# Routing tables of two expert layers in bf16, with another way to find the slots, two input tiles turned earlier and PSUM banks exchanged

## The chip, the cores and the metric

The kernel runs on one core of a Trainium2 chip. The metric is the device time of one execution in microseconds (us), as the median of several runs. Engines are named as in the profile: PE (TensorE), DVE (VectorE), ACT (ScalarE), POOL (GpSimd), SP (SyncE).

## The reference

Two layers work on x of 4 x 256 tokens with 256 features (1024 tokens, 8 tiles of 128). Each adds a gated branch in place of attention (a quantised expert in the first layer, an attention in the second) and then a gated mixture of experts. The change touches only the mixtures:

```python
# first layer: 8 experts, 2 chosen, hidden width 176, and a shared expert
gates = softmax(xf @ router_w.T); topv, topi = top_k(gates, 2)
masked = zeros.at[rows, topi].set(topv); masked = masked / (masked.sum(-1) + EPS)
routed = sum over e of (silu(xf @ wg[e]) * (xf @ wu[e]) @ wd[e]) * masked[:, e]
# second layer: 32 experts, 4 chosen, hidden width 128, clamped at 7, and a shared expert
scores = sqrt(softplus(flat @ router_w.T)); idx = top_k(scores + expert_bias, 4)
topv = take(scores, idx); probs = zeros.at[rows, idx].set(topv / topv.sum(-1))
out = sum over e of probs[:, e] * clamped_swiglu(flat, gate_w[e], up_w[e], down_w[e])
```

## The kernel before

All engines run instruction streams written out by hand, each in program order, and meet only at semaphores; there is no planner. `link` (L640) issues a DVE instruction and waits for its end; `tick` counts one without waiting. Helpers record one line for many uses: on PE L1142 is every transposition, L1145 nearly every matmul.

Both mixtures (F0 and F1) compute only the chosen experts. The token-choice pairs (F0 2048, F1 4096) are sorted by expert and packed into tiles of 128 rows (`packed`: 16 and 32). A "pair" is one expert on one packed tile; as an expert may end within a tile there are `packed + experts - 1` of them (23 and 63), and 8 more steps of a shared expert. The routing builds the tables for this:

- `choose` (L837, DVE): MAX8 and index search per tile, indices to fp32, one comparison with the expert numbers per choice into `chosen` (fp32, choice x tile x expert), summed over choices into a bf16 `mask`.
- `count_choices`, `tokens_before`, PE's `place_choices` (L1283 to L1300): matmuls of the mask with ones give counts per expert (8 of one column); a triangular matrix and ones give the tokens before each (8 matmuls); DVE keeps the counts (L862), then one fp32 matmul adds where each expert begins. The result, in bank 7, is each token's slot for each expert.
- DVE's `place_choices` (L864): slots times `chosen`, summed over experts, give the slot of each choice (`slot_f`), split into tile and position.
- `at_tiles` (L880) and `at_places` (L890): one-hot tables in bf16 from fp32 operands, in groups of 4 (`GROUP`), which PE's `rows_of` (L1312) multiplies into the token and choice of every packed row.
- `count_pairs`, `keep_rows` (tokens known: POOL may gather), `end_pairs`, `begin_pairs`, `spread_pairs` (four fp32 matmuls of one table each, L1333), `keep_pairs` (L941), which gives each pair its expert and tile and raises `pairs_known`.

In F0 these pieces stand in the front of the shared expert (`shared_front`, 16 steps on PE, ACT and DVE, L973 and L1345), one piece behind the DVE multiplication (L988) of a step, as `beside0` (L1070, L1461) says. In F1 they follow one another with nothing beside them.

The pair loop (`pairs`, on PE L1375, ACT L564, DVE L997) is a pipeline. In step i PE turns input tile i (gathered by POOL into a ring of 4) into banks 0 and 1, turns the hidden rows of pair i-4 into banks 4 and 5, does the up-projection of pair i-2 into banks 2 and 3 and the down-projection of pair i-5 into banks 6 and 7. ACT copies the turned tile (`t_xT_kept`), then from it the pair's tile (`t_xT`), at a place it reads from the pair table into registers (L363, eight at a time); it does Silu and copies the turned hidden rows. DVE clips (F1), multiplies, and adds results to the packed rows. Each engine first waits for `pairs_known`; PE in F1 then does ten matmuls on zeros (`keep_busy`, L1245), reads its register table and begins. In F0 banks 0 to 3 hold the shared expert's sums until DVE has added them (`x_done`), and PE's first up-projection waits for that. `keep_probs` (L958), the weight of each choice, stands on DVE ahead of the pair loop; in F0 a memset of padding (L1090) stands ahead of it, and PE waits for that (`hid_padded`).

## Time and profile before

| | us |
|---|---|
| median of 3 runs (lowest, highest) | 377.92 (377.61, 378.39) |
| execution profiled | 375.87 |
| its span, first to last instruction | 374.0 |
| PE busy | 294.7 |
| DVE busy | 252.6 |
| ACT busy | 169.7 |
| POOL busy | 109.9 |

The profile is of one execution. Busy time counts an engine's own work, not its waits. PE's granted clock over the whole span is a mean of 0.884, where 1.00 is 2.4 GHz and 0.50 is 1.2 GHz. F0's routing lies between 78 and 107 us, its pair loop to about 178; F1's routing between 206 and 241, its pair loop to about 358.

### The profile page before, as it was taken

To read this page: it belongs to the slowest core of one execution; us is meant where nothing else is said; L and a number is where in the kernel's file an instruction comes from. 1 tells how busy PE (TensorE), PEld (TensorE's weight loads), DVE (VectorE), ACT (ScalarE), POOL (GpSimd) and SP (SyncE) were. 2 spreads that over 40 slices of the span, in tenths; PEclk is the share of its full clock that TensorE was granted. 3 is DMA by queue.
4 is the path that set the end of the run, shared out by engine and by line. 5 is a ranking of instruction groups with operands and counts; after the bars stand their busy time and mean duration, and the time that the engine had idled before them with its cause. 6 is when DMAs were issued, how large, how long until landed. Compare 5 with 4: busy or idle time off the path is not lost.

```text
span 374.0 us, 6027 instructions
## 1 busy us (share of the span) xinstructions
PE 294.7 (79%) x1551; PEld 231.8 (62%) x1551; DVE 252.6 (68%) x817; ACT 169.7 (45%) x511; POOL 109.9 (29%) x123
## 2 busy tenths in 40 slices
PE   2984757779969999999689223499999999989930
PEld 1874546468846777779257222268888878868810
DVE  4889769846671333334987569647777787877887
ACT  2658537553324554433156400057677655544300
POOL 1110310200325424443122000456655036666300
PEclk9996658999987999999699655589999999999985
DMA  8791000298012111113992000112222012222392
GB/s 254 261 420 45 0 0 2 90 447 293 29 30 85 47 39 56 60 57 107 391 452 92 28 0 0 57 57 85 86 85 83 4 38 92 86 92 80 132 406 93
DMA packets 15311, 44.50 MB, mean 119 GB/s; under 512 B 3120, under 2 KB 9520, under 8 KB 14640
## 3 DMA queue, kind: packets, MB, share of 16 engines
q1 hardware_dynamic: 9200, 30.67, 21.4%
q0 software_dynamic: 4608, 12.59, 10.5%
q10 hardware_dynamic: 1472, 0.87, 0.9%
q8 instruction: 14, 0.23, 0.3%
q14 instruction: 17, 0.14, 0.1%
HBM read 34.68 MB, written 9.44 MB: 118 GB/s over the span
## 4 chain that ended last, share of the span: by engine, by line
PE 65%; DVE 25%; issue 3%; ACT 3%; DMA 2%; DVEq 0%; POOL 0%; ACTq 0%
PE bank L1145 53%; PE bank L1142 11%; DVE xr L1049 5%; DVE stats L680 2%; PE bank L1365 2%; DVE amq L705 2%; DMA space<-in_ctxt 2%; DVE space L893 1%; DVE space L749 1%; DVE space L756 1%; ACT ln L483 1%; DVE space L798 1%; DVE topi L844 1%; DVE space L816 1%; DVE space L854 1%
## 5 line engine op out<-in xcount | busy, mean ns | idle before, releaser
L1145 PE MATMUL bank<-space 128*128 (+5 forms) x682 | 168.6, 383 | 9.9 <-DVE space L893 8.2
L1145 PEld LDWEIGHTS bank<-space 128*128 128x128 f32 (+2 forms) x682 | 114.3, 184 | 36.2 <-DVE space L893 9.4
L445 POOL DMA_INDIRECT space<-ln_rows,token_i x48 | 45.6, 950 | 101.4 <-DVE token_i L908 58.2
L1009 DVE SCALAR_TENSOR_TENSOR space<-space,keep,bank 128x256 f32 x86 | 41.3, 480 | 41.6 <-PE bank L1145 35.1
L1142 PE MATMUL bank<-cst,space 128*128 128x128 f32 (+1 forms) x285 | 56.3, 288 | 15.2 <-DMA space<-in_ctxt 7.1
L452 POOL DMA_INDIRECT results<-space,result_i x48 | 46.7, 973 | 54.1 <-DVE space L1009 53.5
L1142 PEld LDWEIGHTS bank<-cst,space 128*128 128x128 f32 (+1 forms) x285 | 38.6, 148 | 28.8 <-issue 13.4
L580 ACT ACTIVATE space<-space 128x128 f32<-128x128 f32 x71 | 22.0, 310 | 44.9 <-DVE space L1034 44.9
L1034 DVE TENSOR_SCALAR space<-bank 128x256 f32<-128x256 f32 x71 | 30.1, 424 | 17.2 <-PE bank L1145 14.2
L602 ACT COPY space<-space 128x256 f32 x86 | 35.4, 412 | 0.2
L596 ACT COPY space<-bank 128x256 f32<-128x256 f32 x48 | 18.0, 377 | 38.6 <-PE bank L1142 38.4
L586 ACT COPY space<-bank 128x128 f32<-128x128 f32 (+1 forms) x86 | 24.6, 286 | 19.2 <-PE bank L1142 18.8
L1145 PE MATMUL bank<-space,lnT 128*128 128x256 f32 (+1 forms) x128 | 31.7, 371 | 0.0
L425 POOL TENSOR_TENSOR rstd<-var,expo 128x2 f32<-128x2 f32 x16 | 11.8, 739 | 53.1 <-DVE var L697 53.1
L483 ACT ACTIVATE ln<-xr,nmr,rstd 128x256 f32<-128x256 f32 x32 | 17.3, 594 | 17.3 <-DVE nmr L700 17.3
L1026 DVE SCALAR_TENSOR_TENSOR space<-space,own 128x128 f32<-128x128 f32 x63 | 21.9, 347 | 4.3 <-issue 2.5
L1145 PEld LDWEIGHTS bank<-space,lnT 128*128 128x128 f32 x128 | 21.5, 190 | 2.9
L1145 PE MATMUL bank<-zero 128*128 128x512 bf16 x52 | 17.6, 479 | 6.3 <-DVE var L697 3.4
L1049 DVE SCALAR_TENSOR_TENSOR xr<-space,prob,xr 128x256 f32<-128x256 f32 x48 | 19.4, 479 | 0.0
L512 ACT ACTIVATE space<-space,magic,qrc 128x256 f32<-128x256 f32 (+1 forms) x32 | 14.8, 536 | 9.9 <-DVE qrc L760 9.9
L580 ACT ACTIVATE space<-bank 128x176 f32<-128x176 f32 (+1 forms) x31 | 9.3, 300 | 13.9 <-PE bank L1145 12.8
L1026 DVE SCALAR_TENSOR_TENSOR space<-space,own,bank 128x176 f32<-128x176 f32 x23 | 9.0, 392 | 8.0 <-ACT space L580 5.6
(184 smaller groups left out, 340.7 us busy)
## 6 DMA issues: line engine op xcount, KB each, us to landing
space<-in_w SPq DMA_DIRECT2D x1, 6528.0 KB, 19.3
space<-in_w SPq DMA_DIRECT2D x1, 6144.0 KB, 18.8
space<-results SPq DMA_DIRECT2D x8, 512.0 KB, 6.7
space<-in_gu SPq DMA_DIRECT2D x1, 3520.0 KB, 11.5
ln_rows<-ln SPq DMA_DIRECT2D x8, 256.0 KB, 10.2
space<-results SPq DMA_DIRECT2D x8, 256.0 KB, 5.2
space<-in_dn0a SPq DMA_DIRECT2D x1, 1408.0 KB, 15.7
xr<-in_x SPq DMA_DIRECT2D x4, 256.0 KB, 5.9
```

Source lines behind the costliest of these rows:

```text
L445: nc.gpsimd.indirect_dma_start(xg[:, j % RING, :], None, ln_rows[f], bass.IndirectOffsetOnAxis(ap=token_i[:, j:j + 1], axis=0)).then_inc(i ...
L452: nc.gpsimd.indirect_dma_start(results[f], bass.IndirectOffsetOnAxis(ap=result_i[:, j:j + 1], axis=0), xy[:, D * j:D * j + D], None).then_ ...
L483: nc.scalar.activation(ln[:, t, :], xr[:, t, :], ACT.Identity, bias=nmr[:, t:t + 1], scale=rstd[:, t:t + 1]).then_inc(normed, 1)
L580: nc.scalar.activation(sil[:, s % 2, 0:hidden], src, ACT.Silu).then_inc(t_silu[f], 1)
L586: nc.scalar.copy(hT[:, s % 2, 0:F.h_chunks, :], bank[4 + s % 2][:, 0:P * F.h_chunks].rearrange("p (c s) -> p c s", c=F.h_chunks)).then_inc ...
L602: nc.scalar.copy(xT[:, s % 2, :, :].rearrange("p c s -> p (c s)"), xy[:, bass.ds(tiles[s] + D, D)]).then_inc(t_xT[f], 1)
L1009: nc.vector.scalar_tensor_tensor(out_tile, out_tile, keep[:, s:s + 1], bank[6 + s % 2][:, 0:D], ALU.mult, ALU.add).then_inc(t_y[f], 1)
L1026: nc.vector.scalar_tensor_tensor(hid[:, s % 2, 0:hidden], sil[:, s % 2, 0:hidden], own[:, s:s + 1], up, ALU.mult, ALU.mult).then_inc(t_h[f ...
L1034: nc.vector.tensor_scalar(clip[:, s % 2, :], bank[2 + s % 2][:, 0:2 * F.hidden], ALPHA, -ALPHA, ALU.min, ALU.max).then_inc(t_clip[f], 1)
L1049: ins = nc.vector.scalar_tensor_tensor(xr[:, t, :], yk[f][:, t, j, :], prob[:, j, t:t + 1], xr[:, t, :], ALU.mult, ALU.add)
L1142: return nc.tensor.transpose(dst, src, idn)
L1145: return nc.tensor.matmul(dst, lhsT, rhs, start=start, stop=stop)
```

## The change

- Tables that were compared and multiplied in fp32 are kept in bf16, with the tiles innermost: `upto_b` holds 0 to 127, each 8 times over (made by ACT at the start), `topb` the chosen indices, `tile_b` and `pos_b` tile and position.
- `choose` compares "expert above the chosen one" for all choices in one instruction, adds the choices, and takes the mask as the difference of neighbouring experts. The sum over tiles (`below_sum`), multiplied with ones, gives an expert's begin and end, so counts and the matmul on them go. PE's slots take nine bf16 matmuls, and three of one column give the spans.
- The slot of each choice is found by MAX8 over slots times mask, not by a product and a sum for each choice.
- `GROUP` is 8: one `at_places` per choice. PE reads `at_pos` with a step of eight elements.
- The four tables of pairs are spread by one matmul. `pairs_known` is raised twice, for the expert table and for the tile table, ahead of the rest of `keep_pairs`.
- PE turns two input tiles (`EARLY`), and ACT keeps them, before either waits for the pair table; in F1 the matmuls on zeros come before that wait too. ACT reads its register table after the two copies.
- Up-projections go to banks 4 and 5, turned hidden rows to banks 2 and 3; the wait for all of `x_done` moves from the first up-projection to the first turn of hidden rows.
- `keep_probs` is cut into pieces, one in every second step of the pair loop. In F0 the pieces of the routing stand behind other steps, and the padding behind step 7.
- ACT loads the Silu table ahead in both layers.

Of the rewritten routing functions only the new lines stand below.

```diff
-GROUP = 4
+EARLY = 2
+GROUP = 8
...
+        spans_bank = [bank[7 - f][:, 3 * P:3 * P + 3] for f in range(2)]
+        ends_bank = bank[7][:, 2 * P:2 * P + 2]
...
+            act.wait_ge(in_c, 16)
+            act.wait_ge(consts_ready, 1)
+            nc.scalar.activation(upto_b[:], iota.unsqueeze(2).to_broadcast([P, P, GROUP]), ACT.Identity,
+                                 bias=ones_f[:, 0:1]).then_inc(upto_ready, 1)
...
+            def keep_tile(F, i):
+                act.wait_ge(t_xT_psum[F.f], i + 1)
+                nc.scalar.copy(xy[:, D * (i + 1):D * (i + 2)], bank[i % 2][:, 0:D]).then_inc(t_xT_kept[F.f], 1)
+
             def pairs(F):
                 f, steps = F.f, F.pairs + NT
-                act.wait_ge(pairs_known, f + 1)
+                for i in range(EARLY):
+                    keep_tile(F, i)
+                act.wait_ge(pairs_known, 2 * f + 2)
                 tiles = load_tiles(mybir.EngineType.Activation, F, 0)
-                for i in range(steps + 4):
+                for i in range(1, steps + 4):
...
+                            src = bank[4 + s % 2][:, 0:hidden]
...
+            nc.scalar.preload_act_table(ACT.Silu)
...
+                link(nc.vector.tensor_copy(topb[:, 0:k, :], topi[:, :, 0:k].rearrange("p t k -> p k t")))
+                n = e * NT
+                upto = upto_b[:, 0:e, :].rearrange("p e t -> p (e t)")
+                above = above_flat[:, 0:k * n].rearrange("p (k e t) -> p k e t", k=k, e=e)
+                link(nc.vector.tensor_tensor(above, upto_b[:, 0:e, :].unsqueeze(1).to_broadcast([P, k, e, NT]),
+                                             topb[:, 0:k, :].unsqueeze(2).to_broadcast([P, k, e, NT]), ALU.is_gt))
+                halves = above_flat
+                if k == 4:
+                    link(nc.vector.tensor_tensor(above2_flat[:, 0:2 * n], above_flat[:, 0:2 * n], above_flat[:, 2 * n:4 * n],
+                                                 ALU.add))
+                    halves = above2_flat
+                rows = below.rearrange("p e t -> p (e t)")
+                nc.vector.memset(rows[:, 0:NT], 0.0)
+                link(nc.vector.tensor_tensor(rows[:, NT:NT + n], halves[:, 0:n], halves[:, n:2 * n], ALU.add))
+                nc.vector.tensor_tensor(mask_flat[:, 0:n], rows[:, NT:NT + n], rows[:, 0:n], ALU.subtract).then_inc(mask_ready, 1)
+                with nc.allow_low_precision(reason="sums of at most 32 ones are exact"):
+                    nc.vector.tensor_reduce(below_sum[:, 0:e + 1], below[:, 0:e + 1, :], AX_X, ALU.add).then_inc(below_ready, 1)
...
+            def place_choices(F):
+
+                e, k, f = F.n, F.chosen, F.f
+                masked = masked_flat[:, 0:NT * e].rearrange("p (t e) -> p t e", t=NT)
+                dve.wait_ge(slots_ready[f], 1)
+                link(nc.vector.scalar_tensor_tensor(masked.rearrange("p t e -> p e t"),
+                                                    row_bank[:, 0:NT * e].rearrange("p (e t) -> p e t", t=NT), P + 1.0,
+                                                    mask_flat[:, 0:NT * e].rearrange("p (e t) -> p e t", t=NT),
+                                                    ALU.add, ALU.mult))
+                for t in range(NT):
+                    ins = nc.vector.max(slot_max[:, t, :], masked[:, t, :])
                 link(ins)
+
+            def find_places(F):
+
+                k = F.chosen
+                sf, st = slot_f[:, 0:k, :], slot_tile[:, 0:k, :]
+                nc.vector.tensor_copy(sf, slot_max[:, :, 0:k].rearrange("p t k -> p k t"))
+                link(nc.vector.tensor_scalar(st, slot_max[:, :, 0:k].rearrange("p t k -> p k t"), 1.0 / P,
+                                             -(3 * P + 1) / (2.0 * P), ALU.mult, ALU.add))
+                link(nc.vector.tensor_scalar(st, st, MAGIC, MAGIC - 1.0, ALU.add, ALU.subtract))
+                nc.vector.tensor_copy(tile_b[:, 0:k, :], st)
+                link(nc.vector.scalar_tensor_tensor(pos_b[:, 0:k, :], st, -float(P), sf, ALU.mult, ALU.add))
 
             def at_tiles(F):
+                k, m = F.chosen, F.packed
+                n = k * NT
+                one = at_one_flat[:, 0:m * n].rearrange("p (m k t) -> p m k t", m=m, k=k)
+                both = at_tile_flat[:, 0:2 * m * n].rearrange("p (v m i) -> p v m i", v=2, m=m)
+                link(nc.vector.tensor_tensor(one, upto_b[:, 0:m, :].unsqueeze(2).to_broadcast([P, m, k, NT]),
+                                             tile_b[:, 0:k, :].unsqueeze(1).to_broadcast([P, m, k, NT]), ALU.is_equal))
+                ones = at_one_flat[:, 0:m * n].rearrange("p (m i) -> p m i", m=m)
+                nc.vector.tensor_scalar(both[:, 0], ones, place_in_tile, None, ALU.mult)
+                nc.vector.tensor_tensor(both[:, 1], ones, choice_b[:, 0:n].unsqueeze(1).to_broadcast([P, m, n]), ALU.mult)
 
             def at_places(F, g):
 
+                nc.vector.tensor_tensor(at_pos[:, g], upto_b[:], pos_b[:, g:g + 1, :].to_broadcast([P, P, NT]),
+                                        ALU.is_equal).then_inc(at_ready[F.f], 1)
...
+                spans = spans_bank[F.f][0:e, :]
+                begin, n, tile = exp_at[0:e, :], exp_n[0:e, :], exp_tile[0:e, :]
+                dve.wait_ge(spans_ready[F.f], 1)
+                link(nc.vector.scalar_tensor_tensor(tile, spans, 1.0 / P, floors[0:e, :], ALU.mult, ALU.add))
+                nc.vector.tensor_copy(begin, spans[:, 0:1])
                 link(nc.vector.tensor_scalar(tile, tile, MAGIC, MAGIC, ALU.add, ALU.subtract))
+                nc.vector.tensor_tensor(n, spans[:, 1:2], begin, ALU.subtract)
+                link(nc.vector.tensor_tensor(exp_pairs[0:e, :], tile[:, 2:3], tile[:, 0:1], ALU.subtract))
                 last = tick(nc.vector.tensor_tensor(exp_step[0:e, :], tile[:, 1:2], tile[:, 0:1], ALU.subtract))
+                nc.vector.scalar_tensor_tensor(exp_pairs[0:e, :], n, 1.0, exp_pairs[0:e, :], ALU.min, ALU.mult
+                                               ).then_inc(exp_pairs_ready, 1)
...
+                link(nc.vector.tensor_copy(end, ends_bank[0:e, :]))
...
+                nc.vector.tensor_scalar(pair_expert[0:1, 0:m], table[0][0:1, :], float(F.n - 1), float(STRIDE[f]), ALU.min,
+                                        ALU.mult).then_inc(pairs_known, 1)
+                nc.vector.tensor_scalar(pair_tile[0:1, 0:m], tile[0:1, :], float(D), None, ALU.mult).then_inc(pairs_known, 1)
...
+                def choice(j):
+                    link(nc.vector.tensor_tensor(part, masked, slot_max[:, :, j:j + 1].to_broadcast([P, NT, e]),
+                                                 ALU.is_equal))
+                    yield
+                    link(nc.vector.tensor_tensor(part, part, score[:, :, 0:e], ALU.mult))
+                    yield
+                    link(nc.vector.tensor_reduce(prob[:, j, :], part, AX_X, ALU.add))
+                    yield
+
                 for j in range(k):
+                    yield from choice(j)
...
-                dve.wait_ge(pairs_known, f + 1)
+                probs = keep_probs(F, g)
+                dve.wait_ge(pairs_known, 2 * f + 2)
...
+                    if i >= 8 and i % 2 == 0:
+                        next(probs, None)
...
             def beside0(i):
 
                 if i == 1:
-                    keep_counts(F0)
+                    place_choices(F0)
+                if i == 2:
+                    count_pairs(F0)
+                    find_places(F0)
                 if i == 3:
-                    place_choices(F0)
-                if i == 4:
                     at_tiles(F0)
-                if 5 <= i < 5 + F0.packed // GROUP:
-                    at_places(F0, i - 5)
-                if i == 9:
-                    count_pairs(F0)
+                if i in (3, 4):
+                    at_places(F0, i - 3)
+                if i == 6:
+                    keep_rows(F0)
+                if i == 7:
+                    nc.vector.memset(hid[:, :, F0.hidden:], 0.0).then_inc(hid_padded, 1)
+                if i == 8:
+                    begin_pairs(F0)
                 if i == 10:
-                    keep_rows(F0)
-                if i == 13:
-                    begin_pairs(F0)
-                if i == 15:
                     keep_pairs(F0)
 
             shared_front(F0, 2, beside0)
-            nc.vector.memset(hid[:, :, F0.hidden:], 0.0).then_inc(hid_padded, 1)
-            keep_probs(F0, 2)
...
+                mm(row_bank[:, 0:NT * e], before[:], mask_flat[:, 0:NT * e], True, False)
+                for t in range(NT - 1):
+                    mm(slots[:, :, t + 1:], onesb[:], mask[:, :, t:t + 1].to_broadcast([P, e, NT - 1 - t]), False, False)
+                pe.wait_ge(below_ready, f + 1)
+                ins = mm(slots, onesb[:], below_sum[:, 0:e].unsqueeze(2).to_broadcast([P, e, NT]), False, True)
+                if f:
+                    ins.then_inc(slots_psum, 1)
+                for v, first in enumerate((0, 1, 1)):
+                    ins = mm(spans_bank[f][0:e, v:v + 1], below_sum[:, first:first + e], onesb[:, 0:1])
+                ins.then_inc(spans_ready[f], 1)
...
-                if GROUP * g + GROUP == m:
+                    i = NT * g + t
+                    ins = mm(rows, at_pos[:, g, :, t], both[:, :, :, i], i == 0, i == n - 1)
...
-                for v in range(4):
-                    ins = mm(row_bank[:, v * m:v * m + m], ones_f[0:e, :],
-                             begun[0:e, v, 0:m])
-                ins.then_inc(pairs_psum, 1)
+                mm(row_bank[:, 0:4 * m], ones_f[0:e, :], begun[0:e, 0:4 * m]).then_inc(pairs_psum, 1)
...
-                pe.wait_ge(pairs_known, f + 1)
-
                 def load_experts(first):
                     return load_table(mybir.EngineType.PE, pair_expert, F, first, 0, (F.n - 1) * STRIDE[f])
+
+                def turn_tile(i):
+                    after(pe, t_xT_kept[f], i - 1)
+                    pe.wait_ge(in_xg[f][i % RING], 16 * (i // RING) + 16)
+                    for c in range(DC):
+                        ins = turn(bank[i % 2][:, P * c:P * c + P], xg[:, i % RING, P * c:P * c + P], ident)
+                    ins.then_inc(t_xT_psum[f], 1)
 
                 if f:
                     keep_busy(WARM_TILES)
                 else:
                     pe.wait_ge(x_done, X_DONE(f, 1) - NT // 2)
+                for i in range(EARLY):
+                    turn_tile(i)
+                pe.wait_ge(pairs_known, 2 * f + 1)
                 experts = load_experts(0)
-                for i in range(steps + 5):
-                    if i < F.packed:
-
-                        after(pe, t_xT_kept[f], i - 1)
-                        pe.wait_ge(in_xg[f][i % RING], 16 * (i // RING) + 16)
-                        for c in range(DC):
-                            ins = turn(bank[i % 2][:, P * c:P * c + P], xg[:, i % RING, P * c:P * c + P], ident)
-                        ins.then_inc(t_xT_psum[f], 1)
+                for i in range(2, steps + 5):
+                    if EARLY <= i < F.packed:
+                        turn_tile(i)
                     s = i - 4
                     if 0 <= s < F.pairs:
 
                         after(pe, t_hT[f], s - 1)
                         pe.wait_ge(t_h[f], s + 1)
+                        if s == 0 and not f:
+
+                            pe.wait_ge(x_done, X_DONE(f, 1))
                         for c in range(F.h_chunks):
-                            ins = turn(bank[4 + s % 2][:, P * c:P * c + P], hid[:, s % 2, P * c:P * c + P], ident)
+                            ins = turn(bank[2 + s % 2][:, P * c:P * c + P], hid[:, s % 2, P * c:P * c + P], ident)
```

## Rows read from the trace of the kernel before

**Rows 1.** The page, chain that ended last: shares of the span by engine.
```profile
PE 65%; DVE 25%; issue 3%; ACT 3%; DMA 2%; DVEq 0%; POOL 0%; ACTq 0%
```

**Rows 2.** Busy time in stretches: start:end, length, engines (instructions), clock, DMA, GB/s.
```profile
82.70:107.90 25.20, 24.82 (x150) 20.45 (x150) 15.10 (x66) 8.12 (x30) 4.02 (x4) 1.00 0.44 159
...
207.90:247.30 39.40, 13.53 (x78) 7.99 (x79) 28.70 (x99) 3.30 (x10) 4.72 (x5) 0.52 0.05 14
254.00:298.00 44.00, 44.00 (x243) 38.22 (x242) 31.95 (x82) 30.47 (x108) 20.63 (x22) 1.00 0.24 70
...
109.00:111.00 2.00, 0.75 (x4) 0.71 (x4) 1.79 (x10) 0.06 (x1) 0.00 (x0) 0.60 0.00 0
```

**Rows 3.** Timeline of PE, 105 to 119: start, us, instruction, idle before and its releaser.
```profile
105.05 1.07 PE L1145 MATMUL bank<-begun,ones_f 8*128 8x23 f32 x8
...
110.25 1.81 PE L1142 MATMUL bank<-cst,space 128*128 128x128 f32 x6 [2.33 <-DVE space L1090]
112.18 2.71 PE L1145 MATMUL bank<-space 128*128 x4
...
117.29 1.35 PE L1145 MATMUL bank<-space 128*128 x4
...
118.91 2.21 PE L1145 MATMUL bank<-space 128*128 x8
```

**Rows 4.** Timeline of DVE in the second routing, 213 to 234.
```profile
213.58 0.84 DVE L841 MAX8 top<-space 128x8 f32<-128x32 f32 x8
...
215.88 0.19 DVE L846 CAST topf<-topi 128x64 f32<-128x64 uint32 x1
...
217.58 1.89 DVE L854 TENSOR_REDUCE space<-space 128x256 bf16<-128x1024 f32 x1
...
222.41 1.22 DVE L870 TENSOR_TENSOR space<-space,bank 128x1024 f32<-128x1024 f32 x1 [2.27 <-PE bank L1145]
...
226.84 0.49 DVE L887 TENSOR_SCALAR space<-space,cst 128x1024 bf16<-128x1024 bf16 x1
...
228.38 4.90 DVE L893 TENSOR_TENSOR space<-cst,slot_pos 128x512 bf16<-128x512 f32 x8
233.19 0.14 DVE L916 TENSOR_TENSOR exp_at<-exp_at,exp_n 32x1 f32<-32x1 f32 x1
```

**Rows 5.** Timeline of PE in the second routing, 219 to 248.
```profile
219.89 0.40 PE L1145 MATMUL bank<-space,before 128*128 128x256 bf16 x1
...
220.97 1.22 PE L1145 MATMUL bank<-cst,exp_n 32*128 32x256 f32 x2
...
229.12 0.39 PE L1145 MATMUL bank<-space 128*128 128x64 bf16 x4 [6.74 <-DVE space L893]
...
237.46 1.96 PE L1145 MATMUL bank<-begun,ones_f 32*128 32x63 f32 x8 [1.36 <-DVE begun L939]
241.43 4.43 PE L1145 MATMUL bank<-zero 128*128 128x512 bf16 x10 [2.01 <-DVE own L956]
...
247.30 1.12 PE L1145 MATMUL bank<-space 128*128 x4 [0.22 <-ACT space L602]
```

**Rows 6.** Timeline of ACT at the start of the second pair loop.
```profile
246.22 0.65 ACT L596 COPY space<-bank 128x256 f32<-128x256 f32 x2 [34.57 <-PE bank L1142]
...
247.81 1.28 ACT L580 ACT_TABLE_LOAD   x1
```

**Rows 7.** Line L363 on ACT's queue, 240 to 248: count, min/median/max ns.
```profile
L363 ACTq TENSOR_LOAD <-pair_tile x1: 547/547/547, 241.3 to 241.3; - x1
```

**Rows 8.** Timeline of DVE in the first front, one step.
```profile
100.39 0.29 DVE L988 TENSOR_TENSOR space<-space,bank 128x128 f32<-128x128 f32 x1 [1.12 <-ACT space L555]
```

**Rows 9.** Timeline of DVE in the second pair loop, one step.
```profile
269.07 0.42 DVE L1034 TENSOR_SCALAR space<-bank 128x256 f32<-128x256 f32 x1 [0.34 <-PE bank L1145]
```

**Rows 10.** Waits: who waited for whom, us in total, times, longest.
```profile
PE bank L1142 <- DMA space<-in_ctxt: 7.1, 1, 7.1
```

188 lines of the change are left out of this document (65 added, 123 removed).

## The prediction

> **What bounds the kernel now.** I read the page's chain first, then stretches, then the timelines around the routing. The chain that ended last is mostly PE, with a quarter on DVE [rows 1]; which stage gives which is seen in the stretches [rows 2]. In the first FFN's front (82.7 to 107.9) and in the second FFN's pair loop (254 to 298) PE is busy 98 to 100% at full clock. From 207.9 to 247.3 (the second routing) PE works 13.5 of 39.4 us, DVE 28.7, at a granted clock of 0.52. So that stage is a chain of small dependent DVE instructions with short PE visits, and nothing lies beside it: what leaves it leaves the end time. A second hole is the seam between the first front and the first pair loop: PE is idle for 2.33 before 110.25, waiting for the write of L1090 on DVE (so its last front matmul ended at 107.92), turns tiles and starts the first up-projection at 112.18 [rows 3]. In that hole the clock falls to half (mean 0.60 in 109 to 111, so the full 2.4 GHz ends there) [rows 2], and the same four up-projection matmuls cost 2.71 at 112.18 against 1.35 at 117.29 [rows 3].
>
> The execution profiled took 375.87 us, 1.87 around its span of 374.0. The sum is made against that; the median of the timed runs, 377.92, lies 2.05 above it, and I carry that offset over.
>
> **Second routing, in order** [rows 4] (DVE) and [rows 5] (PE). Prices: 1024 fp32 elements on DVE 1.22 (L870); 256 elements 0.42 (L1034 in [rows 9]); tiny ones 0.19 (L846) plus 0.04 to the next linked one. No row shows a two-tensor DVE instruction with all operands bf16. Its ends are L887 (1024, bf16 in and out, one tensor: 0.49) and the fp32 1.22. L887 is the nearest in type, and only the second tensor is new; I take 0.65 for 1024, 0.40 for 512, 0.29 for 256, with 0.04 to a linked successor and 0.07 less where nothing waits.
>
> a) Choosing, from 215.88 to the mask at 219.47: 3.59. After: cast 0.23, `is_gt` 0.69, add of halves 0.44, memset 0.08, add 0.33, subtract 0.29 = 2.06, gain 1.5 (ends 1.8 and 0.4). The sum over tiles (`below_sum`) ends while PE does its first eight matmuls.
> b) PE's slots, 219.47 to 222.41: 2.94. After: 0.14 to start, 1.08 for the same eight (219.89 to 220.97), 0.40 for one more of 256 bf16 columns (the L1145 at 219.89) = 1.62; the wait for the kept counts and the fp32 matmul of 1.22 go. Gain 1.3. The three spans matmuls run behind it.
> c) and d) 222.41 to the first `at_places` at 228.38: 5.97. After: masked slots 0.46, eight MAX8 0.88 (213.58), five tiny ones 0.85, `is_equal` 0.69, two more tables 0.40 and 0.58 = 3.86, gain 2.1 (ends 2.5 and 1.0).
> e) `at_places`: eight of 512 take 4.81 (228.38 to 233.19). Four of 1024 at 0.58 = 2.3, gain 2.5. Ends 0.2 and 3.0, the latter held by PE's eight small matmuls per group (0.39 for four, L1145 at 229.12, so about 0.65).
> f) 233.19 to PE's spread at 237.46: two links fewer in the counts (0.3), one subtract (0.19) for two more tiny matmuls (0.1): gain 0.4.
> g) Spread: eight instructions 1.96. One matmul of 252 fp32 columns is the x2 of 1.22 at 220.97: gain 0.75.
> h) From the spread's end (239.42) to the warm-up at 241.43: 2.0. The warm-up and two turns no longer stand behind the pair table, so all of it goes.
> i) From 241.43 to the first up-projection at 247.30: 5.87. Warm-up 4.43 stays. Then ACT keeps tiles 0 and 1 (from 0.57 after the turn, 0.65 for both [rows 6]), and its table load (0.547 [rows 7]) now comes after them, where the wait for the table used to hide it; copy 0.42. About 2.1 to 2.2, so 6.6: a loss of 0.7. Queued behind ACT's two keeps are that load and the first xT copy, and for that copy waits PE's up-projection. PE's own load lies under the warm-up, and the wait on the table's first part that stands ahead of it is met by then.
> j) The Silu table load, 1.28 at 247.81 [rows 6], goes to ACT's idle time behind the root. It held back the first Silu and the copies of tile 2 behind it, while PE had other work: 0.5 (0.2 to 1.2).
>
> Sum 1.5 + 1.3 + 2.1 + 2.5 + 0.4 + 0.75 + 2.0 - 0.7 + 0.5 = **10.3**. Ends: at fp32 prices 1.1 + 1.1 + 2.3 less, so 5.8; at L887's prices and j at 1.2, 12.2. The gathers follow the token table, about 7.5 us earlier like everything else; the fifth still waits for tile 0's turn, as before.
>
> **First FFN.** Front: PE-bound, so PE's own work counts. The spread there is eight instructions, 1.07 [rows 3], and becomes two of 92 columns, which I put at 0.35 (a fourth is 0.27): 0.7. Eight small matmuls fewer at 0.05 to 0.1: 0.5. Against it: the choice table is one link longer before PE's first turn, 0.2. DVE has 1.12 idle in a step [rows 8]; counts and places (2.0) in step 2, tables and first places (1.3) in step 3 overrun that by 0.9 and 0.2, which the double buffers (nearly a step) take; I allow 0.2. Gain 0.8 (-0.3 to 1.2; the low end with fp32 prices on DVE).
> Seam, 107.91 to 112.18 = 4.27: `hid_padded` and the pair table are ready long before, and with the banks exchanged the up-projection no longer waits for the sums of tiles 4 to 7 (that wait moves to the first turn of `hid`, some 5 us later). What is late next is ACT: turn 0.35, two keeps 0.65, load 0.6 to 0.75 of which some 0.1 overlaps, copy 0.42: 2.05. Gain 2.2 (1.7 to 2.5).
> Clock: the hole shrinks to about 1 us of PE idle and I expect no fall; from 112.18 to the third up-projection at 117.29 were 5.1, at full clock two steps of 1.62 (117.29 to 118.91): gain 1.8, or nothing.
> Sum **4.8**.
>
> **Costed at nothing.** The constant table on ACT at the start (1024 elements, at most four keeps of 0.33): PE sits until 7.1 us for the context's DMA [rows 10], ACT's next work follows that; uncovered it would be 1.3. `keep_probs` (15 pieces in the second FFN, one per two pairs, up to 0.46 each): DVE idles 0.34 per pair waiting for PE [rows 9], 0.68 per two; uncovered it would be 15 x 0.46 = 6.9, wholly only if every piece met a late `hid`. Tile turns ahead: PE did as many turns before its first up-projection already. No DMA issue changes its queue or its place in it.
>
> **Strided stationary reads.** PE reads `at_pos` by contiguous runs now, four matmuls in 0.39 [rows 5]; after, neighbouring columns lie eight bf16 apart. The Trainium skill (SBUF — State Buffer, "Door 1: The DMA port swizzle", the note on "cachelines") says that accesses run at full rate while they hit the same 16-byte line again and pay for every new line; eight bf16 are one line, so by it each of the 48 loads would be slower. No row here shows such a read.
>
> **Rivals.**
> 1) Strided reads cost. At the price of an fp32 spread piece (1.96 / 8 = 0.245 [rows 5]) a group of eight takes 2.0; four of them 8.0 against the 3.0 that DVE gives (three more groups and the counts): 5.0 lost in the second routing, in the first front 16 x 0.08 = 1.3. Time 377.92 - 15.1 + 6.3 = 369.1; half of it, 366. For: nothing of the kind runs now. Against: the reads are of two bytes and the work is small.
> 2) bf16 two-tensor instructions run at the fp32 price: 4.5 less in the second routing, 1.0 in the front: 368.3. For: L893, bf16 out with fp32 in, runs at 4.81 / 8 = 0.60 per 512, the fp32 price. Against: L887.
> 3) The clock falls at the seam all the same (1.8) or the second pair loop starts cold, since PE now idles about 1 us more between warm-up and up-projection (half of 2.5 us): 364.6 to 366. For: it fell in the present hole. Against: the hole halves, and the first loop's rise came within 5 us of its first up-projection.
> 4) Slower than before: the same strided reads so dear that PE holds both routings. 15.1 is used up when 6 groups of eight cost 6g = 15.1 + 3.0 + 0.75, so g = 3.1 us, 0.39 a matmul, four times today's 0.10. Time over 378. Against: no PE load in these rows takes that long.
> 5) The tables are rebuilt but the pair loops stall on DVE's inserted pieces: half of 6.9, 366.3. Against: the idle in [rows 9].
>
> **How the numbers follow.** Likeliest: 377.92 - 10.3 - 4.8 = **362.8**, own range 361 to 364.5, chance 0.52. Rival 1: 0.16, rival 2: 0.11, rivals 3 and 5 together 0.18, rival 4 0.03. The low end is the upper ends, 12.2 + 5.5 gained: 360.2; the high end takes in rivals 1 and 2: 369.2. Faster by over 0.2% (0.76 us, about what can be told from no change): 0.95; within it 0.02, which is rival 4 just short of its point; slower 0.03.
>
> **What would show it.** The mask some 1.5 us after the cast's end; `at_places` near 0.6 apiece; PE's groups of eight under 0.8; warm-up directly behind the spread; no ACT table load near the second first Silu; at the seam a first up-projection about 2 us after the front's end at clock 1.00. Wrong would be: DVE at 1.1 per 1024, PE's groups of eight ending after the counts, a late first hT in either loop, or pair steps longer than 1.62.

## The result, and the profile after

The changed kernel takes 363.73 us (median of 4 runs, 362.88 to 364.92) against 378.15 for the kernel before in the same comparison (4 runs, 377.61 to 378.39): ratio 0.9623, 95% interval 0.9592 to 0.9653. 362.8 was predicted. The execution profiled took 362.88, with a span of 361.1 and a mean granted clock of 0.896; it lies 0.85 under its median, that of before lay 2.3 under its own. So the profiles differ by 13.0 and the medians by 14.4, and the steps below are judged by the profiles.

The chain that ended last, beside [rows 1], and busy time in three stretches, beside [rows 2]: the second routing up to the first up-projection, the first seam, and the part of the second pair loop that lies as far behind its first up-projection (6.70 us) as 254 to 298 did.

```profile
PE 70%; DVE 22%; issue 3%; ACT 2%; DMA 2%; DVEq 0%; ACTq 0%; POOL 0%
```
```profile
208.60:233.40 24.80, 12.32 (x67) 7.76 (x67) 15.69 (x83) 1.19 (x4) 4.81 (x5) 0.54 0.08 21
...
107.50:112.20 4.70, 3.67 (x18) 2.26 (x16) 1.55 (x4) 2.53 (x8) 3.28 (x4) 1.00 0.25 66
...
240.10:284.10 44.00, 44.00 (x242) 37.87 (x241) 35.84 (x96) 30.41 (x107) 20.39 (x22) 1.00 0.24 70
```

DVE's share of the chain fell from 25 to 22%. The clock in the seam is 1.00 where it was 0.60. In this part of the loop PE is busy throughout both times, with 242 matmuls where it ran 243, while DVE's work rose from 31.95 to 35.84: PE all but kept its pace here, and what the loop lost (below) lies mostly behind it.

PE's timeline at the first seam, beside [rows 3]:

```profile
107.35 0.60 PE L1189 MATMUL bank<-cst,space 128*128 128x128 f32 x4
108.20 0.44 PE L1189 MATMUL bank<-cst,space 128*128 128x128 f32 x2 [0.24 <-ACT space L581]
109.42 1.45 PE L1192 MATMUL bank<-space 128*128 x4 [0.79 <-ACT space L621]
...
110.92 1.35 PE L1192 MATMUL bank<-space 128*128 x4
```

The 2.33 us of waiting for DVE are gone; what is late next is ACT (0.24 and 0.79), and the first four up-projection matmuls take 1.45, not 2.71.

DVE's timeline in the second routing, beside [rows 4], then PE's, beside [rows 5]:

```profile
211.15 0.69 DVE L874 TENSOR_TENSOR space<-upto_b,topb 128x1024 bf16<-128x1024 bf16 x1
211.88 0.42 DVE L878 TENSOR_TENSOR space<-space 128x512 bf16<-128x512 bf16 x1
...
214.58 0.59 DVE L893 SCALAR_TENSOR_TENSOR space<-bank,space 128x256 f32<-128x256 f32 x1 [1.28 <-PE bank L1192]
...
218.66 2.49 DVE L926 TENSOR_TENSOR space<-upto_b,pos_b 128x1024 bf16<-128x1024 bf16 x4
...
223.36 0.19 DVE L935 TENSOR_SCALAR row_f<-bank 128x32 f32<-128x32 f32 x1 [1.14 <-PE bank L1192]
```
```profile
219.40 3.85 PE L1192 MATMUL bank<-space 128*128 128x64 bf16 x32 [4.69 <-DVE space L926]
...
226.06 1.20 PE L1192 MATMUL bank<-begun,ones_f 32*128 32x252 f32 x2 [1.18 <-DVE begun L972]
227.20 4.45 PE L1192 MATMUL bank<-zero 128*128 128x512 bf16 x10
...
233.40 1.13 PE L1192 MATMUL bank<-space 128*128 x4 [0.57 <-ACT space L621]
```

Four at_places take 2.49 (eight took 4.90), but PE's 32 small matmuls need 3.85 in one piece, and DVE, which used to find the sums ready, now waits 1.14 for them. The warm-up stands directly behind the spread.

Where the time went, by starts of rows in the two timelines (us). A "hidden tile" is DVE's product of gate and up-projection for one pair (L1026 before, L1073 after); the second loop has 63.

| stretch | before | after | gain | predicted |
|---|---|---|---|---|
| first MAX8 of the first routing to the front's end | 28.26 | 28.08 | 0.18 | 0.8 |
| front's end to the first up-projection | 4.26 | 1.90 | 2.36 | 2.2 |
| first to third up-projection | 5.11 | 3.12 | 1.99 | 1.8 |
| third up-projection to the second routing's first MAX8 | 96.29 | 96.09 | 0.20 | 0 |
| that MAX8 to the first up-projection (a to i) | 33.72 | 24.77 | 8.95 | 9.8 |
| first up-projection to the first hidden tile (j) | 2.15 | 1.97 | 0.18 | 0.5 |
| first to 63rd hidden tile of the second loop | 96.03 | 97.15 | -1.12 | 0 |

With 0.22 ahead of the first MAX8, where only the new constant table was added, these are 13.0; those 0.22 mean little, as that MAX8 comes at 78.62 to 79.82 in the profiles of the changed kernel and the runs below. Three rows call for a cause: the place rows within the routing (step f), the pair loop, and the front.

### The profile page after: what moved, and what is told of

Its sections match the earlier page's. It is cut to its first block, busy times and chain, and to the rows that moved or that the text cites. A ratio compares the mean times of both kernels' runs of the same rounds, so it can differ in the third digit from the quotient of the medians.

```text
span 361.1 us, 5998 instructions
## 1 busy us (share of the span) xinstructions
PE 292.7 (81%) x1527; PEld 230.6 (64%) x1527; DVE 246.4 (68%) x837; ACT 171.2 (47%) x512; POOL 110.1 (30%) x123
## 4 chain that ended last, share of the span: by engine, by line
PE 70%; DVE 22%; issue 3%; ACT 2%; DMA 2%; DVEq 0%; ACTq 0%; POOL 0%
PE bank L1192 56%; PE bank L1189 11%; DVE xr L1098 5%; PE bank L1397 2%; DVE amq L729 2%; DMA space<-in_ctxt 2%; DVE stats L704 2%; DVE space L773 1%; DVE space L780 1%; DVE space L822 1%; DVE topi L868 1%; DVE space L840 1%; ACT ln L498 1%; DVE space L794 1%; DVE mv L714 1%
## 5 line engine op out<-in xcount | busy, mean ns | idle before, releaser
L1056 DVE SCALAR_TENSOR_TENSOR space<-space,keep,bank 128x256 f32 x86 | 41.3, 480 | 40.3 <-PE bank L1192 24.4
L1189 PE MATMUL bank<-cst,space 128*128 128x128 f32 (+1 forms) x285 | 54.7, 282 | 12.0 <-DMA space<-in_ctxt 7.2
L1081 DVE TENSOR_SCALAR space<-bank 128x256 f32<-128x256 f32 x71 | 30.2, 426 | 15.2 <-PE bank L1192 12.6
L1192 PE MATMUL bank<-space,lnT 128*128 128x256 f32 (+1 forms) x128 | 32.7, 381 | 0.0
L1073 DVE SCALAR_TENSOR_TENSOR space<-space,own 128x128 f32<-128x128 f32 x63 | 22.0, 350 | 4.2 <-issue 2.2
L1192 PEld LDWEIGHTS bank<-space,lnT 128*128 128x128 f32 x128 | 22.4, 198 | 3.5
L1192 PEld LDWEIGHTS bank<-zero 128*128 128x128 bf16 x52 | 5.9, 122 | 12.3 <-issue 5.6
```

Source lines behind the costliest of these rows:

```text
L1056: nc.vector.scalar_tensor_tensor(out_tile, out_tile, keep[:, s:s + 1], bank[6 + s % 2][:, 0:D], ALU.mult, ALU.add).then_inc(t_y[f], 1)
L1073: nc.vector.scalar_tensor_tensor(hid[:, s % 2, 0:hidden], sil[:, s % 2, 0:hidden], own[:, s:s + 1], up, ALU.mult, ALU.mult).then_inc(t_h[f ...
L1081: nc.vector.tensor_scalar(clip[:, s % 2, :], bank[4 + s % 2][:, 0:2 * F.hidden], ALPHA, -ALPHA, ALU.min, ALU.max).then_inc(t_clip[f], 1)
L1189: return nc.tensor.transpose(dst, src, idn)
L1192: return nc.tensor.matmul(dst, lhsT, rhs, start=start, stop=stop)
```

## Experiments

All times are from four runs or more per kernel, each beside the kernel before on the same chip; medians of before lay between 376.4 and 377.4 in them, so ratios are compared.

### Why the place rows are late

Either operand of the 32 matmuls is now gathered in steps: the stationary one (at_pos, steps of 8 elements, 16 bytes) and the moving one (the table of tiles and choices, steps of 32 elements, 64 bytes).

**Stationary operand in runs** (stationary_runs):

```diff
-        at_pos = later(F1.chosen, P, NT, dt=BF16)
+        at_pos = later(F1.chosen, NT, P, dt=BF16)
...
-                nc.vector.tensor_tensor(at_pos[:, g], upto_b[:], ...
+                nc.vector.tensor_tensor(at_pos[:, g].rearrange("p t c -> p c t"), upto_b[:], ...
...
-                    ins = mm(rows, at_pos[:, g, :, t], both[:, :, :, i], ...
+                    ins = mm(rows, at_pos[:, g, t, :], both[:, :, :, i], ...
```

> The position table at_pos lies as [choice, tile, position], so PE's stationary operand is read in a contiguous run of 128, and DVE writes it in steps of 128 elements instead. Theory A (the late place rows of the second routing come from the stationary operand's steps of eight elements): the 32 weight loads, 3.60 us in one piece after the change (0.11 each), go back to the 0.06 each that the kernel before shows (four in 0.24); PE then waits for DVE between the groups, its last group ends some 0.8 us behind the last at_places, and the 1.14 us wait of keep_rows for PE falls to 0.3 or less. Theory B (it is the moving operand, which is now gathered in steps of 32 elements): the loads and the wait stay as they are here. Theory C (32 small matmuls at half clock simply take that long): also unchanged, here and with the moving operand in runs. Price on DVE: at_places took 2.49 for four; the masked slots, written with steps, took 0.59 for 256 where 0.46 was expected, so 0.13 more per 256 or 0.5 more per 1024 as an estimate: at_places then 4.4 and the kernel 0.9 us slower than the changed kernel although PE is faster. Without that price it is 1.1 us faster.

**The same with contiguous writes** (stationary_runs_flat): a row of 128 column numbers against each position, repeated 128 times.

```diff
-                nc.vector.tensor_tensor(at_pos[:, g], upto_b[:], pos_b[:, g:g + 1, :].to_broadcast([P, P, NT]), ...
+                nc.vector.tensor_tensor(at_pos[:, g], upto_r[:].unsqueeze(1).to_broadcast([P, NT, P]),
+                                        pos_b[:, g, :].unsqueeze(2).to_broadcast([P, NT, P]), ...
```

> As before for PE (contiguous stationary operand), but DVE also writes contiguous runs: it compares a row of 128 bf16 column numbers, repeated for each tile, with one position repeated 128 times. Theory A expects the weight loads at 0.06 each and no wait of keep_rows for PE, B and C expect the loads at 0.11. For DVE's price there are two ways: it depends on the type alone (all bf16), then at_places stays at 0.62 each and the kernel is 1.1 us faster than the changed one; or it depends on the innermost step, and the position that is repeated along the innermost dimension brings the fp32 price, 1.22 each, so that at_places takes 4.9 and the kernel is about 1.3 us slower than the changed one.

**Moving operand in runs** (moving_runs): in both functions that use the table,

```diff
-  both = at_tile_flat[...].rearrange("p (v m i) -> p v m i", v=2, m=m)
+  both = at_tile_flat[...].rearrange("p (i v m) -> p v m i", v=2, m=m)
```

> Only the moving operand is changed: the table of tiles and choices lies as [choice and tile, value, packed tile], so that each matmul reads 64 contiguous elements, and DVE writes the two halves in steps. Theory A (stationary operand) expects the 32 weight loads and matmuls at 3.60 and 3.85 us as after the change and the 1.14 us wait of keep_rows; theory B (moving operand) expects both near 2.0 in work and the wait below 0.3; theory C expects no change. DVE's two writes of the table (0.7 together after the change) may cost up to 0.5 each more, so the whole kernel is 0 to 1 us slower than the changed one under A and C.

**Positions in fp32** (places_fp32):

```diff
-        pos_b = sb("pos_b", [P, F1.chosen, NT], BF16)
+        pos_b = sb("pos_b", [P, F1.chosen, NT])
```

> One operand of at_places, the positions, is fp32 again (the other and the result stay bf16). Theory A (the gain at at_places, 2.40 us, comes from all operands being bf16): each of the four in the second routing rises from 0.62 towards the fp32 price of 1.22 for 1024 elements, at_places to 4.9, of which 1.1 us was PE's lag behind DVE and now disappears under it: the kernel is 1.3 to 1.5 us slower than the changed one there, and up to 0.5 more in the first front. Theory B (the gain comes from fewer, larger instructions): at_places stays at 0.62 each and the time does not move.

**Moving operand in steps of 8** (moving_steps8), tried after the four above: DVE's innermost run stays eight long, PE steps 16 bytes.

```diff
-  one = at_one_flat[...].rearrange("p (m k t) -> p m k t", m=m, k=k)
+  one = at_one_flat[...].rearrange("p (k m t) -> p k m t", m=m, k=k)
...
-  ins = mm(rows, at_pos[:, g, :, t], both[:, :, :, i], ...
+  ins = mm(rows, at_pos[:, g, :, t], both[:, :, g, :, t], ...
```

> The table of tiles and choices is laid as [value, choice, packed tile, tile], so DVE still works in runs of eight and PE's moving operand lies in steps of 8 elements (16 bytes), not of 32 (64 bytes). Theory A (the price of the moving operand grows with the step): the 32 weight loads in the second routing take 2.4 to 2.7 us, near the 2.38 of the run with contiguous moving elements, DVE's three table instructions stay at 0.69, 0.49 and 0.69, the wait of keep_rows falls from 1.14 to under 0.3, and the spread of the pair table begins 16.4 to 16.6 us behind the first MAX8 instead of 17.43; the kernel 0.9 us faster than the changed one. Theory B (any step costs the same): 3.6 us for the loads and 17.4 us, no gain.

Measured in the second routing, where the clock is 0.50. "Spread" is the start of PE's spread of the pair table, counted from this routing's first MAX8. The loads of the changed kernel were one row of 32, 3.60.

| kernel | stationary, moving in steps of | loads per eight | at_places, four | spread | time, ratio |
|---|---|---|---|---|---|
| changed | 16, 64 bytes | 0.90 | 2.49 | 17.43 | 363.73, 0.9623 |
| stationary_runs | runs, 64 | 0.78 | 18.32 | 32.28 | 384.86, 1.0241 |
| stationary_runs_flat | runs, 64 | 0.78 | 4.63 | 18.57 | 364.22, 0.9678 |
| moving_runs | 16, runs | 0.60 | 2.70 | 22.20 | 369.62, 0.9816 |
| places_fp32 | 16, 64 | 0.86 | 4.62 | 18.64 | 364.35, 0.9683 |
| moving_steps8 | 16, 16 | 0.96 | 2.49 | 17.69 | 364.58, 0.9658 |

PE's weight loads in the run with the moving operand in runs, and one group of the run with the stationary one in runs:

```profile
226.73 2.38 PEld L1192 LDWEIGHTS bank<-space 128*128 128x128 bf16 x32 [10.65 <-DVE space L926]
```
```profile
220.62 0.78 PEld L1195 LDWEIGHTS bank<-space 128*128 128x128 bf16 x8 [5.30 <-DVE space L928]
```

The first is 0.60 per eight, and even that is DVE's pace (an at_places each 0.6 to 0.7), the second 0.78: it is mostly the moving operand. Between two kernels that differ in the stationary operand alone (stationary_runs_flat and places_fp32) a group differs by 0.08. So theory B of the first run (the moving operand) holds in the main (at least 0.30 per eight, against 0.08 for the stationary one), and theory C (half clock alone) falls. Theory A of moving_steps8, that smaller steps would be cheaper, was wrong: 16-byte steps of the moving operand cost as much as 64-byte steps or more (4.10 for the 32 matmuls, the wait 1.40).

But neither cure pays, as DVE has to write what PE reads. The table written in steps of 128 bytes, from the run with the moving operand in runs:

```profile
219.11 2.51 DVE L921 TENSOR_SCALAR space<-space,cst 128x1024 bf16<-128x1024 bf16 x1
221.22 4.94 DVE L922 TENSOR_TENSOR space<-space,choice_b 128x1024 bf16<-128x1024 bf16 x1
```

They took 0.49 and 0.69 in the changed kernel. In steps of 256 bytes an at_places took 4.82 (median of six) where 0.69 stood; I had estimated 0.5 more per 1024 from the masked slots and found 4.1. The Trainium skill (SBUF — State Buffer, "Door 1: The DMA port swizzle", the note on "cachelines") lets consecutive accesses run at full rate within a 16-byte line and charges each new line. The trace agrees in direction, and in the indifference between 16 and 64 bytes too, as either step takes a new line each time; the size of the price is another for each reader and writer: 0.08 ns for a stationary column (0.08 us in eight loads of 128), at least 0.6 ns for a moving one (0.30 in eight matmuls of 64), 4 ns for an element that DVE writes from two tensors, 2 from one.

The other two rows price the bf16 form itself:

```profile
219.30 4.62 DVE L926 TENSOR_TENSOR space<-upto_b,pos_b 128x1024 bf16<-128x1024 bf16 x4
```

One fp32 operand makes each of the four 1.22 again (0.69 in the changed kernel), and so does a bf16 position repeated along the innermost dimension. The Trainium skill (VectorE: DVE Perf Modes, "What auto-detection actually checks") gives the double rate if every tensor is 16-bit with a step of one; both runs agree, 1.22 against 0.69. On the path this costs 1.14 to 1.21 of the 2.1 that DVE loses, a little under the 1.3 to 1.5 expected, because PE's lag of 1.14 falls to 0.15 to 0.21: with bf16 in place, PE is the bound of this step.

### The seam and its clock

The write of zeros goes back behind the front's last additions (seam_hole); in a second kernel PE works on zeros in the hole (seam_hole_busy).

```diff
-                if i == 7:
-                    nc.vector.memset(hid[:, :, F0.hidden:], 0.0).then_inc(hid_padded, 1)
...
             shared_front(F0, 2, beside0)
+            nc.vector.memset(hid[:, :, F0.hidden:], 0.0).then_inc(hid_padded, 1)
...
+            keep_busy(9)          # in the second kernel alone
             pe.wait_ge(hid_padded, 1)
```

> The write of zeros behind the first experts' hidden columns goes back behind DVE's last additions of the first front, so PE again waits for it ahead of the tile turns; banks, early turns and all else stay. Theory A (this wait made the hole and the hole made the clock fall): PE idles some 2.3 us after the front, the first up-projection comes 2.2 to 2.4 us later than in the changed kernel, takes 2.7 instead of 1.45 for its four matmuls, and by the third up-projection the delay is 4.2 to 4.4; the kernel is about 4.2 us slower than the changed one. Theory B (the second FFN stage behind it, or the gathers, take the delay up): the delay at the third up-projection is there but the last step of the first pair loop is not later by more than 1 us. Theory C (the exchanged banks alone keep the clock up): the delay is 2.3 at both up-projections and the granted clock stays 1.00.

> The same hole, but PE runs nine matmuls of 512 columns on zeros in it (about 0.21 us each at full clock, 1.9 in all) ahead of the wait. Theory A: the granted clock stays at 1.00, the first up-projection is again 2.2 to 2.5 us late but the third no more than that, so that against the run with the bare hole some 1.9 us come back: that is the clock's share. Theory C: no difference from the bare hole.

PE's timeline with the bare hole, then with the zeros:

```profile
108.61 0.70 PE L1396 MATMUL bank<-space 128*128 128x256 f32 x2 [0.36 <-ACT space L577]
110.45 0.66 PE L1188 MATMUL bank<-cst,space 128*128 128x128 f32 x4 [1.15 <-DVE space L1138]
...
112.58 2.71 PE L1191 MATMUL bank<-space 128*128 x4 [0.68 <-ACT space L621]
...
115.51 2.55 PE L1191 MATMUL bank<-space 128*128 x4
```
```profile
107.98 1.89 PE L1191 MATMUL bank<-zero 128*128 128x512 bf16 x8
...
111.77 1.45 PE L1191 MATMUL bank<-space 128*128 x4 [0.78 <-ACT space L621]
```

The hole is 1.15 here, not 2.3, and the first up-projection only 1.37 later behind the front's end (109.31 to 112.58 is 3.27, against 1.90). Yet the clock falls (0.65 from 111 to 113, 0.50 from 113 to 117), as it did in [rows 2], and counted from the front's end the first hidden tile is 2.64 and the last of the loop 4.24 later than in the changed kernel. With zeros in the hole the first up-projection is 1.95 late (the first tile turn comes 1.78 behind the front's end, 0.64 later than with the bare hole, as the zeros outlast the wait) and the last hidden tile no more than 1.95: the clock alone is 2.3 us net, and 4.24 - 1.37 = 2.9 of the bare hole. Theory A holds in kind, C falls; nothing behind took the delay up, so B falls. The medians (367.85 and 365.17, ratios 0.9720 and 0.9679) go the same way, though the runs with the bare hole lie between 364.49 and 369.42 and the one profiled, 369.11, is near their top.

The hole is not the only way to such a fall. In the profile of moving_steps8, whose edit doesn't touch the seam and whose PE waits there (0.24 and 0.79) are those of the changed kernel, the clock fell too, to 0.50 from 111 to 114:

```profile
110.56 2.61 PE L1192 MATMUL bank<-space 128*128 x4 [0.79 <-ACT space L621]
```

From the first to the third up-projection it took 4.81, not 3.12. So of eleven profiles with the hole closed one shows the fall, of two with the bare hole (the kernel before and this run) both: closing it makes the fall rarer and doesn't rule it out. Why it came in that one stays open.

### The pieces in the pair loop, and ACT's table

> Ten of the 15 pieces that work out the probabilities in the second FFN run at once ahead of its pair loop, in the 5.07 us in which DVE waits there for the first up-projection; the loop keeps the last five. Theory A (the pieces slowed the loop: the lead over the kernel before shrank by 1.1 us in it): ten pieces at about 0.42 take 4.2 to 4.6 us and fit, the loop is 0.7 us shorter (ten of fifteen), the kernel 0.2% faster than the changed one. Theory B (the loop lost its 1.1 us to something else, the gathers or ACT's order): the loop is as long as in the changed kernel, the time the same within 0.1%. If the pieces take more than 5.07 us the first clip is late and the run is slower by the rest.

```diff
                 probs = keep_probs(F, g)
+                for _ in range(10 if f else 0):
+                    next(probs)
```

One such piece in the changed kernel's loop stands between a clip (L1081) and the next sum (L1056), and the idle time of [rows 9] ahead of the next clip is gone:

```profile
243.56 0.43 DVE L1081 TENSOR_SCALAR space<-bank 128x256 f32<-128x256 f32 x1 [0.34 <-PE bank L1192]
243.90 0.42 DVE L1001 TENSOR_TENSOR space<-space,slot_max 128x256 f32<-128x256 f32 x1
244.46 0.48 DVE L1056 SCALAR_TENSOR_TENSOR space<-space,keep,bank 128x256 f32 x1
```

With ten of the fifteen ahead the loop (first to 63rd hidden tile) takes 96.11, against 97.15 in the changed kernel, 97.13 to 97.63 in eight other runs with all pieces inside, and 96.03 before. Theory A holds, and here more than in proportion: ten pieces gave all back. In the three later versions with ten pieces ahead the loop takes 96.42 to 96.63, so about half to two thirds came back there.

PE's steps show where the pieces hurt. From 240.54 to 282.90, with the first twelve (0.42 each), PE's steps take 42.36, where the same steps took 42.06 before (254.68 to 296.74): 0.30 in all. From 282.90 to 292.51, with the last three (0.23 to 0.42 each), six steps take 9.61, where they took 8.93 (296.74 to 305.67) before and 8.94 with ten pieces ahead: 0.68. In these later steps no input tile is turned any more, PE's steps took 1.41 to 1.61 before and not 1.62, and DVE mostly had no wait left to fill. Such a step before, and one with a piece after:

```profile
302.48 0.42 DVE L1034 TENSOR_SCALAR space<-bank 128x256 f32<-128x256 f32 x1
303.02 0.48 DVE L1009 SCALAR_TENSOR_TENSOR space<-space,keep,bank 128x256 f32 x1
303.42 0.35 DVE L1026 SCALAR_TENSOR_TENSOR space<-space,own 128x128 f32<-128x128 f32 x1
303.89 0.43 DVE L1034 TENSOR_SCALAR space<-bank 128x256 f32<-128x256 f32 x1
```
```profile
283.01 0.20 DVE L1011 TENSOR_REDUCE rsum<-prob 128x8 f32<-128x32 f32 x1
283.24 0.17 DVE L1012 TENSOR_SCALAR rsum<-rsum 128x8 f32<-128x8 f32 x1
283.56 0.48 DVE L1056 SCALAR_TENSOR_TENSOR space<-space,keep,bank 128x256 f32 x1
```

With ten pieces ahead the last five run in the early, longer steps. The time is 362.78, ratio 0.9617 (0.9591 to 0.9644): 1.0 us is about what five rounds cannot tell here, so the loop's row decides, not the median.

> ACT reads its table of tile addresses ahead of the two early tile copies, not between them and the first copy into xT; in both FFNs the table is known by then. Theory A (the read stands in the chain of both seams): it runs while PE turns the tiles (first FFN) or works on zeros (second), so each first up-projection comes 0.3 to 0.5 us earlier, the kernel 0.6 to 1.0 us faster than the changed one. Theory B (the read was hidden, ACT waits for PE anyway): the same time. A third way: in the first FFN ACT still has the last hT copies of the front ahead of it, and the read comes too late to gain, so 0.3 to 0.5 us from the second FFN alone.

```diff
+                act.wait_ge(pairs_known, 2 * f + 2)
+                tiles = load_tiles(mybir.EngineType.Activation, F, 0)
                 for i in range(EARLY):
                     keep_tile(F, i)
-                act.wait_ge(pairs_known, 2 * f + 2)
-                tiles = load_tiles(mybir.EngineType.Activation, F, 0)
```

In the first seam the copy into xT now follows the two early copies at once, and PE's wait falls from 0.79:

```profile
108.77 1.45 PE L1192 MATMUL bank<-space 128*128 x4 [0.23 <-ACT space L621]
```

That is 1.34 behind the front's end, 0.56 sooner. In the second seam the last early copy to the up-projection is 0.44, not 0.79. Theory A by the rows; the time, 363.24, ratio 0.9636, doesn't show it.

### A version from these

Four edits together, those with zeros in the hole at the front's start, and a last version that spreads the pieces over DVE's waits and leaves the steps of 8 out.

> Four edits together: the moving operand in steps of 8; ACT's table of tile addresses read ahead of the early copies; ten of the 15 probability pieces ahead of the second pair loop; and in the second FFN the ten matmuls on zeros divided as four, tile turn, three, tile turn, three, so that ACT's copies run beside the last ones. From the profiles so far: 0.9 for the first, 0.55 in the first seam and 0.35 in the second for the second, 1.04 for the third (the loop 96.1 instead of 97.15), and for the fourth the 1.96 us from the first tile turn to the first up-projection, of which 0.5 are the turns themselves, so 1.0. Sum 3.8: about 360 us, ratio 0.953. Rival: the clock in the second FFN does not rise in the divided zeros; then the loop's first steps run at half clock and the fourth edit loses 1 us or more instead of gaining it: 362. Second rival: the earlier gathers run into DVE's pieces or POOL's queue, the loop longer than 96.1.

> As the four edits, and PE works on nine 512-column matmuls of zeros (1.9 us at full clock) in the hole of about 2.1 us that the first routing's choice leaves between the second and the first turn of the first front. In three of nine profiles the granted clock fell in or just behind that hole, in two of them late enough to cost the front 1.7 us (in one the front's second and third steps took 2.1 and 2.5 us instead of 1.5 and 1.4). Theory A: the clock stays up in every execution, the spread between runs narrows, the median 0 to 0.8 us under the four edits alone. Theory B (the clock falls for another reason): no change, or some 0.2 us slower where the zeros outlast the hole.

> The four edits again without the steps of 8 (which made the 32 matmuls 4.10 us long, not shorter) and with the zeros in the front's hole; the ten early probability pieces no longer stand in one block, which held the first clip in the run of the four edits (DVE was done with them 0.3 us before it, 2.0 us after the first up-projection began): two now stand in DVE's 1.14 us wait for the place rows, two in its 1.29 us wait for the pair table, six behind the table. Theory A (what bounded the four edits was the block of pieces): the spread begins at 17.4 us behind the first MAX8 as in the changed kernel, the first clip at 24.9 instead of 25.9 to 26.0, the loop is 96.1 to 96.4, and with 0.55 from the first seam the profile is 2.4 to 2.7 us shorter than that of the changed kernel: ratio 0.953 to 0.957. Rival: the pieces in the waits delay the rows behind them by their links, 0.2 to 0.4 each, and the gain at the first clip is gone: 0.960. Second rival: what the earlier start gains is lost again in the first steps of the loop, where the gathers (one per 1.25 us) or the clock hold PE: the first clip is early, but the last hidden tile is only the loop's 1.0 earlier.

```diff
             count_pairs(F1)
+            probs1 = keep_probs(F1, 3)
+            next(probs1)
+            next(probs1)
             keep_rows(F1)
             begin_pairs(F1)
+            next(probs1)
+            next(probs1)
             keep_pairs(F1)
-            pairs(F1, 3)
+            pairs(F1, 3, probs1, 6)    # six more ahead of its loop
...
                 for i in range(EARLY):          # this part in all three
+                    if f:
+                        keep_busy(WARM_TILES[i])    # (4, 3, 3)
                     turn_tile(i)
+                if f:
+                    keep_busy(WARM_TILES[EARLY])
...
+                    if i == 1:                  # shared_front, in the last two
+                        zb = zero[:].bitcast(BF16)
+                        for _ in range(9):
+                            mm(row_bank[:], zb[:, 0:P], zb)
```

The four edits gave 362.49, ratio 0.9622, no gain to be told. The first up-projection came 0.84 sooner behind the first MAX8 (23.93), but the first clip at 25.97 where it had been at 25.93: the block of ten pieces ran from 228.66 to 233.20, past that up-projection. With the zeros at the front's start it was 362.01, 0.9613. Four of the nine profiles read for it had a fall of the clock between 78 and 88 us, not three as I had put it (six of all fourteen, none of the last three versions, of which one has no zeros there); the spread between runs (361.46 to 363.89, against 361.50 to 364.22) did not narrow, so what those zeros are worth stays open.

The last version took 360.89 (5 runs), ratio 0.9586, interval 0.9559 to 0.9613. Its first clip comes 24.59 behind the first MAX8, its loop takes 96.50, its first front and seam 0.54 less: 2.5 in all, as theory A had it, though the loop is 0.1 longer than it allowed and the ratio just above its 0.953 to 0.957. Its span is 357.7, 3.4 under the changed kernel's, of which 0.8 arose ahead of the first routing, where nothing differs. It beats the kernel before; over the changed kernel the profile shows the gain, while the two intervals overlap from 0.9592 to 0.9613. DVE's two waits, now filled:

```profile
221.36 0.43 DVE L1004 TENSOR_TENSOR space<-space 128x256 f32<-128x256 f32 x1
222.00 0.19 DVE L935 TENSOR_SCALAR row_f<-bank 128x32 f32<-128x32 f32 x1 [0.22 <-PE bank L1199]
...
226.02 0.22 DVE L981 TENSOR_TENSOR tile_f<-cst,bank 128x63 f32<-128x63 f32 x1 [0.58 <-PE bank L1199]
...
231.86 0.42 DVE L1083 TENSOR_SCALAR space<-bank 128x256 f32<-128x256 f32 x1 [0.88 <-PE bank L1199]
```

## Why the prediction was right, and where it was wrong

**Second routing.** a) 1.56 for 1.5, b) 1.32 for 1.3, c, d) 1.89 for 2.1 (the masked slots took 0.59, not 0.46), e) 2.40 for 2.5, g) 0.76 for 0.75, h) 2.07 for 2.0. The bf16 price chosen between two distant rows, 0.65 for 1024, measured 0.69 alone and 0.62 in a row of four; rival 2 (the fp32 price) fell. i) cost 0.33, not 0.7.

**Step f failed**: a loss of 0.72 in place of a gain of 0.4. The failing term is the one under e, "PE's eight small matmuls per group ... about 0.65": a group took 0.96, PE's last group ended after the counts, which the prediction had named as a sign of being wrong, and DVE waited 1.14. Rival 1 came true for about a quarter of its price (1.1 here and 0.4 in the front, of 6.3), and mostly not by its reason: I had watched the stationary read, and the runs put most of it on the moving operand, whose layout the same diff changed and which the prediction never mentions. At 0.60 per group, as in the run with that operand in runs, DVE would have had the sums when it came for them, as it did there. Against f the loss is 1.1; i gave 0.4 of it back, and the routing in all is 0.85 short.

**"Costed at nothing" failed** for keep_probs: the loop lost 1.12. The idle time of 0.68 per two pairs was there in the steps that [rows 9] shows, and twelve pieces cost only 0.30 in them. But that row is from a step with a tile turn, and the last three pieces stand in steps without one, where PE is done sooner and DVE has next to no idle time: they cost 0.68. Rival 5 was this, at a third of its price.

**First FFN.** Seam (2.36 for 2.2) and clock (1.99 for 1.8) held in the profile, ACT being late next as forecast. Putting the hole back cost 1.37 at the first up-projection and, through the clock, 2.3 to 2.9 more behind it; what the exchange of banks gave by itself was not tried. That the clock stayed up was likely and not sure: the first half of rival 3 came true in one of the eleven profiles with the hole closed.

**The front's 0.8 was mis-sized**: 0.18. The failing term is the spread, put at 0.7. Its busy time fell from 1.07 to 0.45, but it lengthened the front by 0.57 both times: before, it stood where PE would else have waited for ACT (from the turn at 104.85 to the front's end it took 3.07 with the spread; from the same turn in the changed kernel, at 105.02, it takes 2.50 without it, with a second wait of 0.36 in its place), and after, it stands in a full step (1.98 where others take 1.41). The sixteen place matmuls, put at no change, added 0.76 in four groups before and add 1.13 in two. Against that, fewer small matmuls for counts and slots gave 0.75, not 0.5 (the three steps from 82.72 took 5.61, those from 82.61 take 4.86).

**j)** gave 0.18 to the first hidden tile, just under its range of 0.2 to 1.2. Undoing it, or the order of warm-up and pair table in h, was not tried by itself; both rest on the two timelines.

So the sum, 15.1, was 2.1 too high against the profile, from f, the loop and the front. The time came out within 0.9 since the profile of before lay 2.3 under its median and that of after 0.85: the offset that I carried over gave back 1.2. That part of the agreement is luck.

## What to carry to other kernels

When a diff changes a layout, price both ends of each tile: who writes it in which steps and who reads it in which, and both operands of a matmul. Work "put into idle time" has to be checked against every step that it will stand in, not against one: the same kind of piece cost next to nothing where PE had 1.62 us of work in a step, and some two thirds of its own length where PE's steps were shorter. Waits of known length ahead of the loop took pieces for nothing. A hole of little over 1 us on PE can cost twice its length again in the stage behind it through the clock, so close the hole or fill it; the zeros that filled it kept the clock at 1.00 in the one profile there is.
